# An attention and expert block on one core: another order of work in the first and the last unit

**Profiler page.** One profiled execution on the slowest core, in us unless ns is written; L12 is line 12 of the kernel. 1 busy time (PEld: TensorE's weight loads), 2 busy tenths in 40 slices (PEclk: granted clock), 3 DMA queues, 4 the chain that ended last, 5 costly groups with the idle time before them and its releaser, 6 DMA issues.

```text
span 1679.4 us, 25467 instructions
## 1 busy us (share of the span) xinstructions
PE 1487.9 (89%) x8224; PEld 574.9 (34%) x8224; DVE 848.6 (51%) x1946; ACT 1586.1 (94%) x2639; POOL 526.9 (31%) x865
## 2 busy tenths in 40 slices
PE   2888989999999989999899999999999998999885
PEld 1322323333333333333343333333333333333323
DVE  5433434665346653566456553466535664455315
ACT  1899999999999999999999999999999999999990
POOL 3323233332233322333332322343223433333210
PEclk8998999999999999999999999999999999999997
DMA  5332332332434313333233234333143432332300
GB/s 160 97 120 91 94 114 91 124 94 76 129 104 138 111 38 123 122 121 104 89 116 123 95 91 130 114 116 104 51 129 114 129 114 65 115 123 82 95 26 26
DMA packets 95005, 172.05 MB, mean 102 GB/s; under 512 B 15504, under 2 KB 82064, under 8 KB 82576
## 3 DMA queue, kind: packets, MB, share of 16 engines
q1 hardware_dynamic: 94272, 169.15, 32.6%
q10 hardware_dynamic: 592, 1.18, 0.3%
HBM read 111.55 MB, written 58.72 MB: 101 GB/s over the span
## 4 chain that ended last, share of the span: by engine, by line
ACT 86%; PE 7%; issue 4%; DVE 2%; DMA 1%; SPq 0%; DVEq 0%; POOL 0%; ACTq 0%
ACT scores L488 56%; ACT probs L498 27%; ACT probs L500 3%; PE scores L544 2%; PE y_ps L573 1%; PE side L583 1%; PE scores L551 1%; PE side L602 0%; SPq L322 0%; DMA x_in<-in_L_attn_x 0%; PE scores L652 0%; DMA qk_parts<-parts 0%; PE scores L592 0%; PE scores L602 0%; DVEq L789 0%
## 5 line engine op out<-in xcount | busy, mean ns | idle before, releaser
L488 ACT ACTIVATE scores<-scores 128x1024 f32<-128x1024 f32 x1024 | 1067.1, 1119 | 24.5 <-PE scores L544 24.2
L544 PE MATMUL scores<-stack 96*128 96x512 bf16 x2048 | 584.6, 385 | 84.9 <-ACT scores L488 38.3
L498 ACT ACTIVATE probs<-scores 128x1024 f32<-128x1024 f32 x512 | 491.3, 1106 | 7.1 <-PE scores L551 5.7
L551 PE MATMUL scores<-stack 96*128 96x512 bf16 (+3 forms) x1536 | 337.3, 331 | 50.9 <-ACT scores L488 38.9
L394 POOL TENSOR_SCALAR_AFFINE_SELECT probs<-probs 128x256 f32<-128x256 f32 (+1 forms) x640 | 243.4, 408 | 392.4 <-ACT probs L498 224.5
L573 PE MATMUL y_ps<-probs,v_sb 128*32 128x512 f32 (+3 forms) x3072 | 331.8, 504 | 4.1 <-POOL probs L394 4.1
L544 PEld LDWEIGHTS scores<-stack 96*128 96x128 bf16 x2048 | 152.8, 97 | 493.8 <-ACT scores L488 203.5
L488 ACT ACTIVATION_READ_ACCUMULATOR scores<-scores 128x1 f32 x1024 | 297.3, 290 | 0.0
L404 POOL TENSOR_TENSOR parts<-rest,parts 128x512 bf16<-128x512 f32 x124 | 143.2, 1155 | 292.1 <-DVE parts L856 292.1
L551 PEld LDWEIGHTS scores<-stack 96*128 96x128 bf16 x1536 | 117.2, 98 | 307.9 <-ACT scores L488 158.0
L402 POOL TENSOR_TENSOR rot<-raw,cos_sb 128x512 f32<-128x512 f32 x62 | 89.0, 1436 | 397.2 <-DVEq L866 397.2
(11 more groups left out here) (121 smaller groups left out, 1062.7 us busy)
## 6 DMA issues: line engine op xcount, KB each, us to landing
stack<-qk_parts SPq DMA_DIRECT2D x762, 128.0 KB, 2.6
qk_parts<-parts SPq DMA_DIRECT2D x127, 384.0 KB, 2.6
out<-x_mid SPq DMA_DIRECT2D x32, 256.0 KB, 2.8
x_in<-in_L_attn_x SPq DMA_DIRECT2D x7, 1024.0 KB, 5.3
x_in<-in_L_attn_x SPq DMA_DIRECT2D x2, 512.0 KB, 4.5
stack<-qk_parts ACTq DMA_DIRECT2D x6, 128.0 KB, 4.4
probs<-in_L_attn_Wqkv SPq DMA_DIRECT2D x1, 512.0 KB, 5.8
cos_sb<-in_cos SPq DMA_DIRECT2D x1, 512.0 KB, 6.5
```

The source lines that it names most:

```text
L488: nc.scalar.activation(src, src, ACT.Exp, scale=SCALE, accum_out=den[:, g % 2, i, j:j + 1]).then_inc(exp_done, 1)
L498: nc.scalar.activation(probs[:, chunk % 2, j, :], src, ACT.Exp, scale=SCALE).then_inc(exp_done, 1)
L544: mm = nc.tensor.matmul(tile[:, half * HALF:(half + 1) * HALF], q[:, j, i * P:(i + 1) * P], k[:, j, half * HALF:(half + 1) * HALF], start= ...
L551: mm = nc.tensor.matmul(tile[:, col:col + n], k[:, h, i * P:(i + 1) * P], q[:, h, q0:q0 + n], start=True, stop=True)
```

**Starting point.**

| what | value |
|---|---|
| time, median of 3 | 1684.34 us (1682.81 to 1684.56) |
| the profiled execution | 1680.97 us |
| its span | 1679.4 us |
| ACT busy | 1586.1 us, 94% |
| PE busy | 1487.9 us, 89% |
| DVE busy | 848.6 us, 51% |
| POOL busy | 526.9 us, 31% |
| share of the chain that ended last: ACT | 86% |
| granted clock of PE, mean | 0.978 |

**Reference program.**

```python
def attn(x, Wqkv, Wout, bout):          # 16 heads of 16
    q, k, v = split(x @ Wqkv)
    q_rot, k_rot = rotate(q), rotate(k)
    num = exp(einsum('bhqd,bhkd->bhqk', q_rot, k_rot) * scale)
    den = sum(exp(einsum('bhqd,bhkd->bhqk', q, k) * scale), axis=-1)
    attn = where(causal, num / den, 0.0)             # den runs over all keys
    y = einsum('bhqk,bhkd->bhqd', attn, v)
    return y @ Wout + bout

def ffn(x, Ws1, Ws2, W1, W2, Wr):        # 8 experts, top 2
    out_shared = sq_relu(x @ Ws1) @ Ws2
    top_vals, top_idx = top_k(x @ Wr, 2)
    prob = trunc(softmax(top_vals) placed at top_idx)
    out_routed = sum over experts of prob * (sq_relu(x @ W1[e]) @ W2[e])
    return out_shared + out_routed

x = x + attn(layernorm(x), Wqkv, Wout, bout)
x = x + ffn(layernorm(x), Ws1, Ws2, W1, W2, Wr)
```

**Patch.** In the first unit, ScalarE writes the high bf16 part of q and k straight from PSUM, VectorE makes the middle and the low part (the low one was GpSimd's), and the raw copy comes after. The plain stack is filled by pairs of heads in transfers of half the size, and the unit begins with 16 denominators, which need the first pair alone, in place of 5. The side tiles and the products with v of this unit have steps of their own.

The last unit has its own order too: its numerators come early, the denominators of the upper half of the rows before those of the lower half. Its side tiles finish the shared layers of batch 6 sooner, and then begin the end of the last batch for its upper half (norm, two projections, two transposes). What is left runs behind the loop in the new order END_TILES, with layer-norm statistics for four blocks at a time. The stores of the last batch start when each pair of blocks is ready, no longer after the experts' branch; if the branch is taken, all four are stored again.

```diff
 ORDER = [5, (0,), 4, (1,), 3, (2,), 7, (3,), 6, (4,), 7]
+ORDER_FIRST = [16, (0,), 1, (1,), 1, (2,), 1, (3,), 1, (4,), 12]
+ORDER_LAST = [0, (0,), 4, (1,), 0, (2,), 7, (3,), 11, (4,), 10]
...
+    (6, 9, 20, 21, 25, 29, 30, 31, 35, 44, 46, 48),
+    (21, 23, 26, 28, 31, 33, 35, 38, 40, 42, 45, 47),
...
-TAKE_Y = [47, 42, 37, 42]
+TAKE_Y = [47, 42, 37, 42, 36, 39]
...
+    {0: ("acc", 3), 2: ("ffn", 4), 5: ("ffn", 5), 9: ("ffn", 6), 17: ("ffn", 7), 37: ("end", 0),
+     38: ("end", 1), 40: ("end", 2), 47: ("end", 3), 49: ("end", 4)},
+    {0: ("qk", 0), 4: ("v", 0), 8: ("turn", 1), 10: ("v", 1), 14: ("qk", 2), 18: ("v", 2), 22: ("turn", 3), 24: ("v", 3)},
...
+END_TILES = [("norm", 0), ("acc", 2), ("acc", 3), ("t2", 2), ("t2", 3), ("norm", 1), ("up", 2),
+             ("logits_t", 1), ("acc", 0), ("acc", 1), ("up", 3), ("down", 2), ("t2", 0), ("t2", 1),
+             ("logits", 1), ("down", 3), ("logits_t", 0), ("up", 0), ("up", 1), ("logits", 0), ("down", 0),
+             ("down", 1), ("routed", 0)]
+RECIPROCALS_LAST = (5, 35)
+BRANCH_LAST = 28
...
+        def first_fill(engine, a, term, heads, stacked):
+
+            part = (Q_TERMS, K_TERMS)[a][term]
+            src = scratch[0].rearrange("c s (d h) t -> c s d (h t)", h=HG)
+            cols = slice(heads * HG // 2 * C, (heads + 1) * HG // 2 * C)
+            engine.dma_start(stack[term:ROWS:TERMS, 0, 0, a, cols], src[part, a][:, cols]).then_inc(stacked, 16)
...
             sp.sem_inc(plain_sent, 32)
-            src = scratch[0].rearrange("c s (d h) t -> c s d (h t)", h=HG)
-            for term, part in enumerate(Q_TERMS):
-                sp.dma_start(stack[term:ROWS:TERMS, 0, 0, 0, :], src[part, 0]).then_inc(plain_stacked[0], 16)
+            for term in range(TERMS):
+                first_fill(sp, 0, term, 0, first_stacked)
+            for term in range(TERMS):
+                first_fill(sp, 0, term, 1, plain_stacked[0])
             sp.wait_ge(low_ready, 4)
             first_parts(1, 1, rot_sent)
+            for term in range(TERMS):
+                first_fill(sp, 1, term, 1, plain_stacked[0])
             fill_stacks(0, 0, 1, rot_sent, rot_stacked)
...
-            for g in range(G):
-                send_out(B - 1, g)
+            for n, pair in enumerate((2, 3, 0, 1)):
+                send_out(B - 1, pair, n)
             sp.wait_ge(out_sent, at1(B, 16 * G, 0))
+            sp.wait_ge(out_again, 16 * G)
...
             for half in range(2):
                 act.wait_ge(full["qk"], half + 1)
+                nc.scalar.activation(parts[:, half, 0, :], bank(4 + half), ACT.Copy).then_inc(first_ready, 1)
+            for half in range(2):
+                act.wait_ge(taken["qk"], half + 1)
                 nc.scalar.activation(raw_of[half], bank(4 + half), ACT.Copy).then_inc(raw_ready, 1)
...
-            for term, part in enumerate(K_TERMS):
-                act.dma_start(stack[term:ROWS:TERMS, 0, 0, 1, :], src[part, 1]).then_inc(plain_stacked[0], 16)
+            for term in range(TERMS):
+                first_fill(act, 1, term, 0, first_stacked)
...
+                if kind == "end":
+                    if t == 0:
+                        for k0, b0, n0 in before:
+                            pe.wait_ge(taken[k0], (at1 if k0 in ("ffn", "gen") else at)(b0, TILES[k0], n0 + 1))
+                    pe.wait_ge(end_taken, t)
+                    end_tile(t, side)
+                    return []
...
-            for t in range(2):
-                norm_tile(last, 1, t, bank(t))
-            for t in range(4):
-                acc_tile(last, 1, t, bank(2 + t))
-            for t in range(4):
-                t2_tile(last, t, bank(t))
...
+            for n in range(IN_LOOP, len(END_TILES)):
+                pe.wait_ge(end_taken, n - 2 * RING + 1)
+                end_tile(n, bank(n))
...
+            def high_reciprocals(b, g):
+
+                dve.wait_ge(exp_done, at(b, G * NSTEP, g * NSTEP + LAST_HIGH_DEN + 1))
+                nc.vector.reciprocal(rden[:, NB // 2:NB, g % 2, :], den[:, g % 2, NB // 2:NB, :])
+                settle()
...
             for half in range(2):
-                dve.wait_ge(raw_ready, half + 1)
-                first_split(half, raw_of[half])
+                dve.wait_ge(first_ready, half + 1)
+                nc.vector.tensor_tensor(rest_of[half], bank(4 + half), parts[:, half, 0, :], ALU.subtract).then_inc(taken["qk"], 1)
+                settle()
+                nc.vector.tensor_copy(parts[:, half, 1, :], rest_of[half]).then_inc(middle_ready, 1)
+                settle()
+                nc.vector.tensor_tensor(parts[:, half, 2, :], rest_of[half], parts[:, half, 1, :], ALU.subtract
+                                        ).then_inc(low_ready, 1)
```

More of the change, by code:

```diff
@@ L61, with unit_steps @@
 ORDER = [5, (0,), 4, (1,), 3, (2,), 7, (3,), 6, (4,), 7]
-def unit_steps():
-    steps, dens = [], [("den", j, i) for j in range(HG) for i in range(NB)]
-    for item in ORDER:
+ORDER_FIRST = [16, (0,), 1, (1,), 1, (2,), 1, (3,), 1, (4,), 12]
+ORDER_LAST = [0, (0,), 4, (1,), 0, (2,), 7, (3,), 11, (4,), 10]
+def unit_steps(order, dens):
+    steps, dens = [], list(dens)
+    for item in order:
         if isinstance(item, tuple):
@@ L71, in unit_steps, with unit_of @@
     return steps
[L74 to L78, removed]
+STEPS = [unit_steps(ORDER, [("den", j, i) for j in range(HG) for i in range(NB)])] * G
+STEPS.append(unit_steps(ORDER_LAST, [("den", j, i) for half in (1, 0) for j in range(HG)
+                                     for i in range(half * NB // 2, (half + 1) * NB // 2)]))
+STEPS.append(unit_steps(ORDER_FIRST, [("den", j, i) for j in range(HG) for i in range(NB)]))
+NSTEP = len(STEPS[0])
+LAST_STEP = [{c: max(s for s, x in enumerate(steps) if x[:2] == ("num", c)) for c in range(5)} for steps in STEPS]
+FIRST_DEN = [next(s for s, x in enumerate(steps) if x[0] == "den") for steps in STEPS]
+FIRST_NUM = [next(s for s, x in enumerate(steps) if x[0] == "num") for steps in STEPS]
+LAST_HIGH_DEN = max(s for s, x in enumerate(STEPS[G]) if x[0] == "den" and x[2] >= NB // 2)
+def unit_of(b, g):
+    return G if b == B - 1 and g == G - 1 else G + 1 if b == 0 and g == 0 else g
 PIECES = [(0, 0), (0, 1), (1, 0), (1, 1), (2, 0), (2, 1), (2, 2), (3, 1), (3, 0), (3, 2), (4, 0), (4, 1)]
@@ L132, in runs @@
         return False
+    if last and g == G - 1:
+        return True
     return not (last and (kind == "xt" or kind in ("qk", "turn") and g == G - 1))
@@ L218, in block @@
         out_sent = sem("out_sent")
+        out_again = sem("out_again")
         scores_ready = sem("scores_ready")
@@ L419, in load_experts @@
                                        ).then_inc(expert_loaded, 16)
+                    if b == B - 1:
+                        pool.wait_ge(taken["gen"], at1(b, TILES["gen"], TILES["gen"]))
+                        pool.wait_ge(out_sent, at1(B, 16 * G, 0))
+                        for pair in range(G):
+                            pool.dma_start(out_v[b][:, 2 * pair:2 * pair + 2, :], x_mid[:, 2 * pair:2 * pair + 2, :]
+                                           ).then_inc(out_again, 16)
                 with pool.Else():
                     pool.sem_inc(expert_loaded, 32 * E)
+                    if b == B - 1:
+                        pool.sem_inc(out_again, 16 * G)
             def batch(b, first, last):
@@ L442, in batch @@
                             low_part(b1, g1, t)
-                        if (g, s) == BRANCH and not first:
+                        if s == branch_step(b, g) and not first:
                             load_experts(b - 1)
@@ L455, in _ @@
             pool.wait_ge(tables_loaded, 32)
[L456 to L461, removed]
+            pool.wait_ge(raw_ready, 2)
+            pool.wait_ge(low_ready, 2)
+            for half in range(2):
+                nc.gpsimd.tensor_tensor(rot_of[half], raw_of[half], cos_sb[:, half * HALF:(half + 1) * HALF], ALU.mult
+                                        ).then_inc(first_product, 1)
+            for half in range(2):
+                pool.wait_ge(middle_ready, half + 3)
                 nc.gpsimd.tensor_tensor(parts[:, half, 2, :], rest_of[half], parts[:, half, 1, :], ALU.subtract
@@ L474, in batch @@
                 for g in range(G):
-                    for s, step in enumerate(STEPS):
+                    for s, step in enumerate(STEPS[unit_of(b, g)]):
                         act_step(b, first, g, s, step)
@@ L485, in act_step @@
                     _, j, i = step
-                    if s == FIRST_DEN and not (first and g < 2):
+                    if s == FIRST_DEN[unit_of(b, g)] and not (first and g < 2):
                         act.wait_ge(den_used, at(b, G, g - 1))
@@ L555, in heads_step @@
             def heads_step(b, first, g, s):
-                piece = PV_AT[g][s]
+                piece = PV_AT[unit_of(b, g)][s]
                 c = piece[0]
@@ L762, in _ @@
             pe.wait_ge(raw_ready, 2)
+            pe.wait_ge(taken["qk"], 2)
```

(86 more changed lines are left out.)

102 lines of the change are left out of this document (75 added, 27 removed).

**Estimate beforehand.** ScalarE, busy 94% between first and last exponential, was taken to set the pace, so only head and tail could gain: 1684.3 - 9.5 (head) - 13 (tail) + 1.5 (last unit) = 1663.3 us, range 1656 to 1671 us.

**Effect.** The kernel now needs 1.7% less time.

The changed kernel took 1655.47 us (median of 4 executions, 1654.17 to 1656.88), the kernel before 1684.24 us (median of 4, 1682.81 to 1684.56). The ratio is 0.983 with a 95% interval of 0.9818 to 0.9842.

A forecast was written before the change was run, and what follows sets the result against it.

The forecast's parts named there:

- 8 and 13 us: Head and tail: 9.5 us off the head less 1.5 us cost in the last unit, and 13 us off the tail.
- First scores about 3 us earlier: Head: high part straight from PSUM, low part on VectorE beside it; first scores near 38 us instead of 41.
- Sixteen denominators cover the rotated stack: First unit: sixteen denominators last to 55 us, the rotated stack is ready about 49 us; 8 us of idle ScalarE filled.
- the deduction for the clock: Head: 1.5 us taken off the gain for scores and side tiles that run while TensorE's granted clock is low.
- The head as a whole: Head: 3 + 8 = 11 us of idle ScalarE filled, less 1.5 us, gives 9.5 us.
- In the last unit the new waits of TensorE may cost 1.5 us: Last unit: TensorE's new waits for VectorE may cost 1.5 us, as the ring holds only three score tiles.
- The 6.5 us after the last addition stay: Tail: the time from the last addition to the program's end stays 6.5 us.
- The chain left over adds up to 23 to 24 us: Tail: one half's reciprocals, norm, projections, statistics, transposes, logits and up and down tiles take 23 to 24 us.
- the tail's 13 us: Tail: from 43.3 us behind the last exponential to about 30 us, so 13 us less.
- 1684.3 less the gain: Whole kernel: 1684.3 us before, less 9.5 and 13 us, plus 1.5 us, gives 1663.3 us.

**Why the direction was right and the time too long.**

The main cause of the 28.8 us is that ScalarE, whose 1587 us of work did not change, stands idle for less time at both ends. With the changed head alone the kernel took 1671.49 us, with the changed end alone 1668.19 us, against 1683.0 us in the same job: 11.5 and 14.8 us, together 26.3 us (24.6 us by the ratios of 0.65% and 0.81%). The traces of the kernel before and of the changed one differ by 24.7 us: 10.8 us up to the last exponential, 13.9 us behind it. That split was forecast as 8 and 13 us, 21 us in all. The steps that failed are three terms of that sum: the gain of the earlier first scores, the cost put on the last unit, and the stores at the end, which were put at no gain. Two errors of the other sign, in the first unit and in the chain of the tail, hid part of them.

**"First scores about 3 us earlier": mis-sized, 5.8 us.** Only the splits were counted: the low part of the second half was ready at 25.9 us in place of 28.6 us, 2.7 us. The fills were left out. With transfers of 128 KB the way from the first fill's issue to the first score product was 9.15 us, with 64 KB for the first two heads 5.92 us, and the kernel with whole fills took 1659.05 us, 3.6 us more than the changed one. The traces show why: twelve transfers were issued within 4 us from two queues; those of 128 KB took 4.1 to 4.6 us to land, those of 64 KB 2.3 to 2.4 us, and the DMA engines' busy share was high in both (0.78 from 26 to 34 us with the whole fills, 0.85 from 30 to 35 us with the half ones). Over the whole kernel before, the 762 fills of 128 KB that one queue issued have a median of 2.6 us from issue to landing. The Trainium skill ("DMA: Bandwidth & Descriptors", section "Anatomy of one DMA — SWDGE (gpsimd) path") gives a transfer issued by GpSimd a fixed part of about 2 us beside its bytes. By the fixed part and the rate on that page of the Trainium skill 64 KB would need 2.15 us, an estimate; the 2.3 to 2.4 us measured here, for transfers issued by SyncE and ScalarE, are near it. By the same page of the Trainium skill a single transfer of 128 KB would need about 2.3 us, an estimate too; the trace has 4.1 to 4.6 us, with up to twelve of them in flight.

**"Sixteen denominators cover the rotated stack": right in the mechanism, but the 8 us it was to give, 6.5 us after the deduction for the clock, were too many.** It gave 3.2 us up to 100 us. Of the 20 us from 40 to 60 us, 8.1 were idle before; 1.4 of these lay ahead of the first exponential, already counted in the earlier start, so they were counted twice. Idle from the first exponential to 100 us fell from 6.8 to 3.5 us. What stayed idle is the low clock and the dense numerators: the second exponential waited 1.45 us for a score tile at half clock, as it had before, and 1.7 us were lost between 60 and 80 us, where nothing had been lost before. The head as a whole (9.5 us forecast, 10.5 us in the traces up to the last unit) looks better forecast than its terms were. That the order is needed was shown by the kernel with five denominators in front: ScalarE stood 8.65 us before its first numerator, TensorE's granted clock averaged 0.66 from 45 to 60 us, and the time was 1667.34 us, 10 to 12 us more than with sixteen. Its idle time from the first exponential to 100 us was 13.7 us against 3.5 us.

**"In the last unit the new waits of TensorE may cost 1.5 us": failed.** From 1560 us to the last exponential ScalarE was idle for 0.35 us, against 0.68 us before. The end tiles stand among the last denominators, where ScalarE takes 1.03 us for a score tile and TensorE 0.43 us; three tiles of ring were enough. This term had the wrong sign and is 1.8 us of the miss.

**"The 6.5 us after the last addition stay": failed, they became 3.2 us.** Before, all four stores waited for the experts' branch: the last addition ended at 1672.90 us, the first store was issued at 1674.39 us, and four had to be issued (2.15 us) and land. After, two stores had gone out while the tail still ran, and only the last two were left. The change says so, and the sum did not take it up. With the stores held for the branch, the end came 9.1 us behind the last addition and the time was 1662.13 us, 5 to 7 us more; it is more than the 3.3 us that the traces show because the new order also puts the routed count behind the last addition, where only stores that do not wait for it can hide it.

**"The chain left over adds up to 23 to 24 us": too short for the traced execution, 26.2 us, and nearly right for others.** From the last exponential to the last addition the changed kernel took 26.15 us. With the same code there, the kernel with the changed end alone took 24.2 us, those with whole fills and with five denominators 24.4 us, that with the stores held 26.0 us. The windows of TensorE over just this stretch (stretch, length, busy us, granted clock, DMA share, GB/s), first the changed kernel, then the changed end alone:

```profile
1625.36:1651.51 26.15, 19.12 (x72) 0.74 0.06 20
```

```profile
1637.03:1661.25 24.22, 17.21 (x72) 0.79 0.07 22
```

The same matmuls kept TensorE busy for 1.9 us longer where more of the stretch ran at 1.2 GHz and less at 2.4 GHz, and the chain is 1.9 us longer; which level a tile meets differs between executions of equal code. The sum took its durations from the trace of the kernel before, whose own tail ran partly at the lower level (granted clock 0.50 from 1650 to 1660 us). A part of the difference may also be the order of tiles: in the changed kernel VectorE had the normalised half ready at 1628.16 us, and TensorE began its projections at 1630.92 us, as an up tile and a logits tile of the other half stood in front of them at a granted clock of 0.50. No run separates the order from the clock. In this trace the error of about 2.7 us hid most of the 3.3 us of the stores, so that the tail's 13 us look better forecast (13.9 us) than their terms were; that is luck.

**What moved the tail.** Not its new order: with all end tiles behind the loop the tail was 42.7 us, against 43.3 us before, and the kernel took 1669.62 us. The five tiles in the last unit (one half's norm, its two projections with the statistics, two sets of transposes), which need the upper half's denominators first, take 13.1 us off the way to the last addition, 39.25 to 26.15 us. Once half of the work has moved, splitting the statistics costs nothing in the loop; when it has not, they stand in the chain twice, 3.7 us the second time.

**What remains.** Between the two traces the terms add up to 24.7 us, 3.7 us more than the forecast. The other 4.1 us between that and the medians are the choice of executions: the trace of the kernel before, from which all durations of the forecast came, is 3.3 us quicker than its median, that of the changed kernel 1.0 us slower than its own. A forecast as "1684.3 less the gain" takes the idle time of one quick execution and the start of another. The medians of the kernel before in three jobs were 1684.24, 1683.0 and 1685.74 us. The traces show three places where equal code took different times: the eight q/k products of the head (3.7 to 6.2 us), the units between 150 and 1500 us (ScalarE idle for 3.7 to 6.1 us over the eight traces, 3.9 us in that of the kernel before), and the tail above. Of the 1.6 us less idle between 100 us and the last exponential, 1.2 us lie between 100 and 150 us, in the units behind the first. The first unit's order is not shown to cause them, as with five denominators in front ScalarE was just as busy there (48.85 us, against 48.87 us with sixteen and 47.65 us before); executions with equal code there differed by up to 0.9 us, and the cause stays open.

**What to carry to other kernels.**

When one engine sets the pace, its work is fixed and a change at the ends is worth what it takes from that engine's idle time: from start to first work, from first work to steady work, and from last work to the end, each measured as one interval so that no microsecond is counted twice. In the head, start with the work that needs the least data and cut the transfers in front of it to just that data; in the tail, finish half of the rows while the pacing engine still works on the other half, and let no store wait for a decision whose effect can be repaired afterwards. Reordering the tail without moving anything out of it gave nothing. And when a forecast takes its durations from one trace, take its starting time from the same execution.

**What the runs showed of the hardware.**

The same eight q/k products of the head, 128x512 f32 with the same weights, took two different times. Timelines of the kernel after, and of the kernel with the changed end alone:

```profile
17.03 5.81 PE L657 MATMUL scores<-xnt,w_qk 128*128 128x512 f32 x8 [0.78 <-ACT xnt L562]
```

```profile
17.05 3.67 PE L651 MATMUL scores<-xnt,w_qk 128*128 128x512 f32 x8 [0.78 <-ACT xnt L558]
```

The granted clock shows 1.00 for 15 to 20 us in both, and nothing else runs on these tiles. Of the eight traces three had 3.67 us (the changed head alone, the changed end alone, whole fills) and five 5.74 to 6.18 us (5.74 us in the kernel before). What follows in the head is shifted by about 2 us, a good quarter of the spread of the kernel before. The weight loads between the products show where the time goes. Kernel after, and changed end alone:

```profile
20.58 0.34 PEld L657 LDWEIGHTS scores<-xnt,w_qk 128*128 128x128 f32 x1 [0.52 <-issue]
21.39 0.19 PEld L657 LDWEIGHTS scores<-xnt,w_qk 128*128 128x128 f32 x1 [0.48 <-issue]
```

```profile
19.27 0.19 PEld L651 LDWEIGHTS scores<-xnt,w_qk 128*128 128x128 f32 x1 [0.24 <-issue]
```

In the slow execution they take 0.34 us and start 0.85 us apart until 21.4 us, then 0.19 us and 0.43 us apart; in the quick one they have the short values from 17.6 us on. Elsewhere in the trace of the kernel after, weight loads of this shape take 0.35 us at a granted clock of 0.50 (1642 us) and 0.2 us at 1.00 (62 us). The Trainium skill ("TensorE: Matmul & The Clock Gate", section "What's actually happening") says that the clock has two levels and that the moment of its change varies from run to run. The durations agree with a part of the products at 1.2 GHz, although the clock column reads 1.00 there; so in this stretch the durations are the better guide. Why three executions left the lower level sooner was not found.

The first two exponentials of the changed kernel lie 2.56 us apart (35.55 and 38.11 us), as the score tiles and a side tile between them ran at half the clock after 11.7 us without work; from 40 us on the granted clock is 1.00. The kernel before had the same 2.56 us (41.36 and 43.92 us), so this cost moved with the start and did not grow. A head that starts its pacing engine early pays this once, and pays it again wherever TensorE is left idle, as in the kernel that puts only five denominators before its first numerator (0.66 from 45 to 60 us).
